# Masked attention on TensorE: filling the two score units of a pair block by block, and writing masks ahead of scores

## The chip, the cores and the metric

The kernel runs on all 8 cores of one Trainium2 chip. Each core takes two of the 16 batches and works alone: nothing is exchanged between cores. The metric is the device time of the slowest core in microseconds (us). Of the engines, TensorE (PE; its weight loads are PEld in the profile) multiplies, VectorE (DVE) reduces, ScalarE (ACT) computes exponentials and copies, GpSimd (POOL) masks and adds, and SyncE (SP) issues most transfers. PSUM, the memory that TensorE writes, has eight banks of 128 partitions by 512 fp32 columns.

## What is computed

```
xn = layernorm(x)                                    # x: (16, 512, 128)
q, k, v = xn @ Wq, xn @ Wk, xn @ Wv                  # 16 heads of 8
a = softmax(where(causal, q @ k.T / sqrt(8), -inf))  # per head, 512 x 512
s = (a @ v) @ Wout
g = silu(ffn(xn))                                    # silu(xn@Wg) * (xn@Wu) @ Wd, int weights / 127
out = x + s * g
```

## The kernel before, in words

A core's heads are cut into 8 **quarters** n (4 per batch, 4 heads each). Attention of a quarter has two passes over its scores.

*Pass 1* finds an upper bound of the scores of each query. It has 5 **row tiles** per quarter (TILES; one or two blocks of 64 queries, 512 score columns or fewer), 40 in all. A tile fills the two PSUM banks of `s1[0]` or `s1[1]` in turn: `side` 0 one bank, `side` 1 the other. Side s uses the rows 64s to 64s+63 of the PE array (its contraction is 64 deep), and the two matmuls d = 0, 1 of a side use the left and right 64 columns. Scores are L746; a mask of -3e38 on the diagonal blocks is added by a small identity matmul, L754, after them. VectorE takes the maxima (L571) and thereby frees the banks. The maxima go through a small matmul (`mx`, L708), a ScalarE copy and a transfer back to `stack`, so that pass 2's scores come with the maximum subtracted.

*Pass 2* makes 10 **units** per quarter (UNITS), 80 in all, at L785. Unit n.i belongs to pair r = i // 2 and side i % 2, so that the units of a pair differ only in the array rows that they use. PASS2 lists the blocks of each pair: one of 512 columns for r = 0 and 1, blocks of 384 and 128 columns for r = 2 and 3, two of 256 for r = 4. Each block is two matmuls (h = 0, 1: the two 64-column halves of the array). A unit fills one bank, mostly one of the ring of three (`s2`), ScalarE takes the exponential of the bank (L522, 128x512) and so frees it, and GpSimd zeroes what lies above the diagonal (L414) once both units of a pair are exponentiated. Pair 7.3 alone is masked by TensorE (L793); of the other `!m` tags in the order none stands on an odd unit, where the code looks for it. Then the **attend** matmuls (L816, fp32, four 32-column tiles) multiply by v; a quarter has four.

What runs in which order is written by hand: `ORDER_TEXT` is one list of words (`row`, `key` for a unit of pass 2, `at`, `mx`, `ev`, `on`, ...), and every engine walks it. Words that need a bank take the next of the ring (`mx` and `on` too), and TensorE waits (`await_free`) until the bank's last reader is done: `exp_done` for a unit, `s1_red` for a row tile, `mT_out` for an `mx`. TensorE's instruction stream is one; an instruction's wait holds up all that is issued behind it.

In `pass1` the side that goes first alternates: side 1 first in the 14 tiles that stand after an odd number of units.

Of the kernel before, what the change touches and what calls it, by code (L numbers as in the profile page):

```python
# [2 lines left out]

# [11 lines left out]
BATCHES, L, D, H = 16, 512, 128, 16  # L15
# [6 lines left out]
QUARTERS = 4  # L22
N_Q = NB * QUARTERS
# [5 lines left out]
G = 64  # L29
# [10 lines left out]
RING = 3  # L40
# [30 lines left out]
up1.2 row row lo1.1!p down0 mx row tab down1 row mid1.1 row down2@o key row key key row key mx key key row key  # L71
key row key key at row key key row key row at at mx key key row key at key key row row key key at key row key
key at mx row key key key at row key at ev row key key on row key key row at key key key row at mx at key row
key key row key at at row key key key row at row key key at at mx key ev!v key wo row key row key!m key on key
key row at row row key!m key oT at mx row key!m key row key at at key row key key at key key key out@a0 key
key!m at at mx key key!m key key!m at key key ev!v key at key!m key key!m at key key!m at key key!m at key!m key
key at at at on ev at ev on@b1 on@a1 oT oT@b0 out@b1 out
"""


# [3 lines left out]
READER = {}  # L84
# [34 lines left out]
HATS_BEFORE, KEYS_BEFORE = before("hat"), before("key")  # L119


def masked_by_pe(n, r):
    return READER.get(("key", UNITS * n + 2 * r + 1)) == "m"


def masks_until(n, r):
# [2 lines left out]
               if not masked_by_pe(q, k))  # L129


LAST_ROW = max(k for k, (name, _) in enumerate(ORDER) if name[0] == "row")


def make_banks():

    bank_of, before, last, turn = {}, {}, {}, 0
    for name, where in ORDER:
        if not where:
            continue  # L140
        if where == "r":
            where, turn = f"r{turn % RING}", turn + 1
        bank_of[name] = where
        before[name] = [last[w] for w in ((where + "0", where + "1") if name[0] == "row" else (where,)) if w in last]
        for w in ((where + "0", where + "1") if name[0] == "row" else (where,)):
            last[w] = name
    return bank_of, before, last


BANK, IN_BANK_BEFORE, LAST_IN_BANK = make_banks()  # L150


def build(nc, x, wq, wk, wv, wout, wg, wu, wd, out):
    ctx = ExitStack()
    with ctx:
        def sb(name, shape, dt=F32):
            return ctx.enter_context(nc.sbuf_tensor(name, shape, dt))

        def pb(name, banks=1):
            return ctx.enter_context(nc.psum_tensor(name, [128, banks, 512], F32))  # L160

        def sem(name):
# [21 lines left out]
        stack = [sb(f"stack{b}", [128, 2 * SL, L], BF16) for b in range(NB)]  # L184
# [8 lines left out]
        oT = [sb(f"oT{b}", [128, L]) for b in range(NB)]  # L193
# [7 lines left out]
        s1 = [pb(f"s1_{n}", 2) for n in range(2)]  # L201
# [3 lines left out]
        bank = {"a0": s1[0][:, 0, :], "a1": s1[0][:, 1, :], "b0": s1[1][:, 0, :], "b1": s1[1][:, 1, :],  # L205
                "o": ov, **{f"r{n}": s2[n][:, 0, :] for n in range(RING)}}
# [3 lines left out]
        late_ready = sem("late_ready")  # L210
# [322 lines left out]
        def _(dve):  # L533
# [86 lines left out]
            for k, (name, _) in enumerate(ORDER):  # L620
# [27 lines left out]
        def _(pe):  # L648
            mm = nc.tensor.matmul
# [10 lines left out]
            def await_free(name):  # L660
                for held in IN_BANK_BEFORE[name]:
                    pe.wait_ge(*read_out(held))
# [64 lines left out]
                                  start=True, stop=True)  # L727
                    last.then_inc(full[kind], 1)

            def pass1(n, t):  # L730
                b, g = divmod(n, QUARTERS)
                m = N_T * n + t
                if m == 0:
# [4 lines left out]
                await_free(("row", m))  # L738
                groups, chunks = TILES[t]
                cols = [0, *itertools.accumulate(G * (group + 1) for group in groups)]  # L740

                def scores(k, side):
                    rows = slice(G * side, G * side + G)
                    for d in range(2):
                        slot = 2 * g + d
                        mm(s1[m % 2][G * d:G * d + G, side, cols[k]:cols[k + 1]],  # L746
                           stack[b][rows, 2 * slot, G * groups[k]:G * groups[k] + G],
                           stack[b][rows, 2 * slot + 1, 0:G * (groups[k] + 1)], start=k == 0, stop=False, skip_group_check=True)

                def mask(side):  # L750
                    rows = slice(G * side, G * side + G)
                    for d in range(2):
                        at = s1[m % 2][G * d:G * d + G, side, :].rearrange("p (n c) -> p n c", c=G)[:, chunks, :]
                        last = mm(at, ident_b[rows, rows], diag[rows, 0:len(groups), :], start=False, stop=True,  # L754
                                  skip_group_check=True)
                    return last


                sides = (1, 0) if KEYS_BEFORE["row", m] % 2 else (0, 1)
                if READER.get(("row", m)) == "w":  # L760
                    for side in sides:
                        for k in range(len(groups)):
                            scores(k, side)
                        last = mask(side)
                else:
                    for k in range(len(groups)):
                        for side in sides:
                            scores(k, side)
                    for side in sides:
                        last = mask(side)  # L770
                last.then_inc(s1_full, 1)

            def pass2(n, i):
                r, side = divmod(i, 2)
                b, g = divmod(n, QUARTERS)
# [4 lines left out]
                dst = bank[BANK["key", m]]  # L780
                rows = slice(G * side, G * side + G)
                for d, j, col in PASS2[r]:
                    slot = 2 * g + d
                    for h in range(2):
                        last = mm(dst[G * h:G * h + G, col:col + L - 128 * j],  # L785
                                  stack[b][rows, 2 * slot + 1, 128 * j + G * h:128 * j + G * h + G],
                                  stack[b][rows, 2 * slot, 128 * j:L], start=not masked_by_pe(n, r) or col == 0, stop=not masked_by_pe(n, r),
                                  skip_group_check=True)
                if masked_by_pe(n, r):
                    pe.wait_ge(late_ready, 3)  # L790
                    for d, j, col in PASS2[r]:
                        for h in range(2):
                            last = mm(dst[G * h:G * h + G, col:col + G * h + G], ident_b[rows, rows], late[rows, G - G * h:2 * G],  # L793
                                      start=False, stop=True, skip_group_check=True)
                last.then_inc(s2_full, 1)

            def attend(n, i):
                j, q0, q1 = ATTENDS[i]
# [26 lines left out]
            for name, _ in ORDER:  # L825
# [4 lines left out]
                elif name[0] == "at":  # L830
                    n, i = divmod(name[1], N_A)
# [36 lines left out]
```

## Time and profile before

| | us |
|---|---|
| median of 3 runs | 99.21 (98.94 to 100.33) |
| the profiled execution | 99.09 |
| span of its slowest core (core 6) | 97.4 (all cores 96.0 to 97.4) |
| outside the span | 1.7 |

Busy shares of the span: PE 93%, DVE 69%, ACT 64%, POOL 50%; PE's weight loads 52%. The granted clock of TensorE was full on five cores and 0.99 on three, core 6 among them. In time the span has three parts: up to 36.6 us projections, feed-forward and the first row tiles; from 36.6 us (unit 0.0) to 88.1 us (the last exponential) the attention stream; then the tail. A busy TensorE is not TensorE at its peak: two, or four, small matmuls run at once in different parts of the array, and the ends are modelled. Starts are the better guide.

### The profile page before, as it was taken

The numbers are of one execution on the slowest core, as the hardware profiler recorded it, in microseconds if no ns is written. First come the engines' busy times: TensorE is split into PE (matmuls) and PEld (weight loads), VectorE is DVE, ScalarE is ACT, GpSimd is POOL, SyncE is SP. The second block draws the span as 40 slices with busy tenths as digits, with TensorE's granted clock in tenths as the row PEclk, the third lists the DMA queues.
The fourth block names the chain that finished last, engine by engine and source line by source line (L and its number), as shares of the span: only waits on it lengthen the run. The fifth ranks groups of instructions, "written<-read, shape, count | busy, mean of one in ns | idle before, by whom it ended". The sixth has DMA issues, their size and how long they took to land.

```text
span 97.4 us, 2985 instructions; the slowest of 8 cores (96.0 to 97.4 us)
## 1 busy us (share of the span) xinstructions
PE 90.2 (93%) x1150; PEld 50.6 (52%) x1150; DVE 67.5 (69%) x138; ACT 62.7 (64%) x128; POOL 48.8 (50%) x102
## 2 busy tenths in 40 slices
PE   4999799999999998999999999999999999999860
PEld 2668344454649883534444646466453632346540
DVE  4584894626899499999879898999999322001660
ACT  0414349567441669977979779687589898993310
POOL 7704307999999116563654354536414547442000
PEclk9999999999999999999999999999999999999997
DMA  0983001244424413224231420000000020000003
GB/s 14 229 212 110 0 0 27 54 110 96 98 68 97 111 34 82 66 57 108 58 85 36 103 66 3 7 0 3 7 0 10 0 86 25 7 0 0 0 0 108
DMA packets 7581, 5.30 MB, mean 54 GB/s; under 512 B 1552, under 2 KB 7312, under 8 KB 7568
## 3 DMA queue, kind: packets, MB, share of 16 engines
q1 hardware_dynamic: 6048, 4.13, 17.6%
q10 hardware_dynamic: 1520, 0.98, 3.8%
q8 instruction: 9, 0.15, 0.7%
q14 instruction: 4, 0.03, 0.1%
HBM read 1.38 MB, written 0.52 MB: 20 GB/s over the span
## 4 chain that ended last, share of the span: by engine, by line
PE 81%; ACT 10%; DVE 4%; issue 2%; POOL 1%; POOLq 0%
PE ov L816 18%; PE s L785 13%; PE s L694 10%; ACT probs L522 9%; PE s L746 8%; PE ov L824 8%; PE s L714 5%; PE s L701 5%; PE s L679 3%; PE s L685 2%; PE s L726 2%; PE s L754 2%; PE ov L701 2%; PE s L657 1%; DVE y_sb L613 1%
## 5 line engine op out<-in xcount | busy, mean ns | idle before, releaser
L571 DVE TENSOR_REDUCE rowmax<-s 128x2 f32<-128x1024 f32 (+3 forms) x64 | 44.7, 753 | 5.7 <-PE s L754 5.4
L522 ACT ACTIVATE probs<-s 128x512 f32<-128x512 f32 x80 | 41.6, 604 | 6.9 <-PE s L785 6.5
L414 POOL TENSOR_SCALAR_AFFINE_SELECT probs<-probs 128x256 f32<-128x256 f32 (+1 forms) x54 | 23.3, 445 | 23.0 <-ACT probs L522 22.8
L785 PE MATMUL s<-stack 64*64 64x384 bf16 (+3 forms) x256 | 22.6, 305 | 0.8 <-ACT probs L522 0.5
L816 PE MATMUL ov<-probs,v_cols 128*32 128x512 f32 (+3 forms) x256 | 22.2, 442 | 0.0
L746 PE MATMUL s<-stack 64*64 64x320 bf16 (+7 forms) x256 | 16.2, 291 | 0.2
L785 PEld LDWEIGHTS s<-stack 64*64 64x64 bf16 x256 | 9.0, 105 | 11.3 <-ACT probs L522 6.3
L746 PEld LDWEIGHTS s<-stack 64*64 64x64 bf16 x256 | 7.0, 105 | 9.0 <-DVE rowmax L571 4.8
L754 PE MATMUL s<-diag,ident_b 64*64 64x128 bf16 (+1 forms) x160 | 10.4, 206 | 0.0
L824 PE MATMUL ov<-ident 128*128 128x256 bf16 x46 | 8.0, 357 | 1.4 <-POOL ident L362 1.4
L816 PEld LDWEIGHTS ov<-probs,v_cols 128*32 128x32 f32 x256 | 5.8, 108 | 6.5 <-issue 5.3
L601 DVE RECIPROCAL rden<-s 128x32 f32<-128x32 f32 (+1 forms) x5 | 1.6, 314 | 8.9 <-PE s L714 8.8
L402 POOL TENSOR_TENSOR hT<-hT,gate_s 128x512 f32<-128x512 f32 x6 | 7.5, 1269 | 0.0
L824 PEld LDWEIGHTS ov<-ident 128*128 128x128 bf16 x46 | 5.7, 126 | 3.4 <-POOL ident L362 1.4
L754 PEld LDWEIGHTS s<-diag,ident_b 64*64 64x64 bf16 x160 | 6.0, 107 | 1.1
L694 PE MATMUL s<-xT,wg_f 128*128 128x512 f32 x12 | 6.2, 602 | 0.0
L694 PE MATMUL s<-xT,wu_f 128*128 128x512 f32 x10 | 5.1, 611 | 0.6 <-DVE xT L584 0.6
L392 POOL MEMSET v_cols<- 128x2048 f32 x2 | 3.6, 1810 | 4.0 <-DVE x_hat L284 4.0
L714 PE MATMUL s<-ident,o_ev 128*128 128x72 f32 x32 | 4.6, 280 | 0.3 <-ACT o_ev L458 0.2
L714 PEld LDWEIGHTS s<-ident,o_ev 128*128 128x128 f32 x32 | 3.9, 191 | 1.5 <-issue 1.1
L701 PE MATMUL s<-wd_f,hT 128*128 128x128 f32 x36 | 4.5, 281 | 0.0
L458 ACT ACTIVATE hT<-s 128x512 f32<-128x512 f32 x5 | 3.0, 597 | 2.2 <-PE s L694 2.1
(94 smaller groups left out, 93.4 us busy)
## 6 DMA issues: line engine op xcount, KB each, us to landing
stack<-parts SPq DMA_DIRECT2D x48, 64.0 KB, 2.0
x_nat<-in_x SPq DMA_DIRECT2D x1, 256.0 KB, 6.6
stack<-mT_sb SPq DMA_DIRECT2D x16, 4.0 KB
y<-y_sb SPq DMA_DIRECT2D x1, 256.0 KB, 2.3
wg_int<-in_wg ACTq DMA_DIRECT2D x1, 192.0 KB, 3.8
wu_int<-in_wu ACTq DMA_DIRECT2D x1, 192.0 KB, 5.6
wd_int<-in_wd ACTq DMA_DIRECT2D x1, 192.0 KB, 6.2
x_nat<-in_x SPq DMA_DIRECT2D x1, 128.0 KB, 2.6
```

The source lines that it names most:

```text
L402: nc.gpsimd.tensor_tensor(hT[b][:, c, :], hT[b][:, c, :], gate_s[b][:, c, :], ALU.mult).then_inc(h_done, 1)
L414: nc.gpsimd.affine_select(out=part, in_=part, compare_op=ALU.is_ge, fill=0.0, base=0, pattern=[[0, part.shape[1]], [1, 128]], channel_mult ...
L522: nc.scalar.activation(probs[n % 2][:, i, :], bank[BANK["key", m]], ACT.Exp, scale=float(E) ** -0.5).then_inc(exp_done, 1)
L571: last = nc.vector.tensor_reduce(rowmax[:, n % 2, :, group], s1[m % 2][:, :, col:col + width], AXIS_X, ALU.max)
L694: mm(dst, w[:, 128 * c:128 * c + 128], xT[b][:, :], start=True, stop=True).then_inc(full[kind], 1)
L701: last = mm(dst[:, 128 * t:128 * t + 128], hT[part][:, c, 128 * t:128 * t + 128], wd_f[:, c, :], start=c == 0, stop=c == HC - 1)
L714: last = mm(dst[:, ON * t:ON * t + ON], o_ev[half % 2][:, 128 * t:128 * t + 128], used_rows, start=True, stop=True)
L746: mm(s1[m % 2][G * d:G * d + G, side, cols[k]:cols[k + 1]], stack[b][rows, 2 * slot, G * groups[k]:G * groups[k] + G], stack[b][rows, 2 * ...
L754: last = mm(at, ident_b[rows, rows], diag[rows, 0:len(groups), :], start=False, stop=True, skip_group_check=True)
L785: last = mm(dst[G * h:G * h + G, col:col + L - 128 * j], stack[b][rows, 2 * slot + 1, 128 * j + G * h:128 * j + G * h + G], stack[b][rows, ...
L816: last = mm(ov[32 * c:32 * c + 32, q0:q1], v_cols[b][:, j, f, sub, c, :], probs[n % 2][:, 2 * r + side, col:col + q1 - q0], start=sub == 0 ...
L824: mm(ov[:, 0:256], halves[:, 0:128], halves, start=True, stop=True)
```

## The change

Pass 2: 18 of the 40 pairs, those whose two `key` words stand next to each other in the order, get the tag `!j`. `pass2` then waits for the banks of both units, and writes block by block: block 0 of side 0, block 0 of side 1, then block 1 of either. The 18 pairs are 1.0, 5.0 and 7.0 (r = 0, named by quarter and r), 3.1 and 5.1 (r = 1), 0.2, 2.2 and 6.2, 0.3, 1.3, 4.3 and 5.3 (384 and 128 columns), 0.4, 1.4, 3.4, 4.4, 5.4 and 7.4 (256 and 256). Pass 1: the masks are written first (`start=True`) and the scores are added, and side 0 is always first. A mode in which a row tile's side is made between the blocks of a unit (`h`) and a wider ring (`wide`) are written but no word uses them. The word `wo`, which no engine acts on, is gone. The order of the words, the banks and the count of instructions are as before; only TensorE's order and waits differ.

```diff
-mx key key key row ...
+mx key!j key row ...
 def masked_by_pe(n, r):
-    return READER.get(("key", UNITS * n + 2 * r + 1)) == "m"
+    return "m" in READER.get(("key", UNITS * n + 2 * r + 1), "")
...
             def pass2(n, i):
...
+                if side == 1 and "j" in READER.get(("key", m - 1), ""):
+                    return
...
-                await_free(("key", m))
...
+                units = [i, i + 1] if "j" in READER.get(("key", m), "") else [i]
+                for unit in units:
+                    await_free(("key", UNITS * n + unit))
+                for c, entry in enumerate(PASS2[r]):
+                    last = [products(n, unit, entry) for unit in units]
...
                 if masked_by_pe(n, r):
+                    last = [mask_unit(n, unit) for unit in units]
+                for mine in last:
+                    mine.then_inc(s2_full, 1)
...
             def pass1(n, t):
...
-                sides = (1, 0) if KEYS_BEFORE["row", m] % 2 else (0, 1)
...
-                    for k in range(len(groups)):
-                        for side in sides:
-                            scores(k, side)
-                    for side in sides:
-                        last = mask(side)
+                    for side in range(2):
+                        mask(n, t, side)
+                    for k in range(len(TILES[t][0])):
+                        for side in range(2):
+                            last = scores(n, t, k, side)
                 last.then_inc(s1_full, 1)
```

On TensorE, in quarter 0, between the `mx` of quarter 1 and the first attend: units 0.4 and 0.5 (banks s_2 and s_0), a row tile, units 0.6 and 0.7. Before:

```order
L785 MATMUL s_2<-stack 64x384 [waits exp_done]
L785 MATMUL s_2<-stack 64x384
L785 MATMUL s_2<-stack 64x128 x2
L785 MATMUL s_0<-stack 64x384 [waits exp_done]
L785 MATMUL s_0<-stack 64x384
L785 MATMUL s_0<-stack 64x128 x2
L746 MATMUL s_0<-stack 64x384 [waits s1_red]
L746 MATMUL s_0<-stack 64x384 x3
L746 MATMUL s_0<-stack 64x128 x4
L754 MATMUL s_0<-diag,ident_b 64x2x64 x4
L785 MATMUL s_1<-stack 64x384 [waits mT_out1]
```

And of the change at the same place:

```order
L798 MATMUL s_2<-stack 64x384 [waits exp_done]
L798 MATMUL s_2<-stack 64x384
L798 MATMUL s_0<-stack 64x384 x2
L798 MATMUL s_2<-stack 64x128 x2
L798 MATMUL s_0<-stack 64x128 x2
L755 MATMUL s_0<-diag,ident_b 64x2x64 [waits s1_red]
L755 MATMUL s_0<-diag,ident_b 64x2x64 x3
L764 MATMUL s_0<-stack 64x384 x4
L764 MATMUL s_0<-stack 64x128 x4
L798 MATMUL s_1<-stack 64x384 [waits exp_done,mT_out1]
```

The second `exp_done` wait has moved ahead of the first unit's matmuls and absorbed that unit's own; the third pair here gets two different waits at its head, where its first unit had one.

On TensorE, in quarter 0, units 0.8 and 0.9 (two blocks of 256 each) and the first attend. Before:

```order
L785 MATMUL s_0<-stack 64x256 [waits exp_done]
L785 MATMUL s_0<-stack 64x256 x3
L785 MATMUL s_1<-stack 64x256 [waits exp_done]
L785 MATMUL s_1<-stack 64x256 x3
L816 MATMUL ov<-probs,v_cols 32x512 [waits masked,g2_done,v_out]
```

And of the change:

```order
L798 MATMUL s_0<-stack 64x256 [waits exp_done]
L798 MATMUL s_0<-stack 64x256
L798 MATMUL s_1<-stack 64x256 x2
L798 MATMUL s_0<-stack 64x256 x2
L798 MATMUL s_1<-stack 64x256 x2
L854 MATMUL ov<-probs,v_cols 32x512 [waits masked,g2_done,v_out]
```

The blocks of the two sides alternate, and nothing of unit 0.8 is issued before unit 0.9's bank is free.

## Rows read from the trace of the kernel before

**Rows 1.** The page's chain that ended last: shares of the span by engine
```profile
PE 81%; ACT 10%; DVE 4%; issue 2%; POOL 1%; POOLq 0%
```
**Rows 2.** All waits: engine and line, what it waited for, us in total, times, longest
```profile
ACT probs L522 <- PE s L785: 6.5, 13, 1.1
PEld s L785 <- ACT probs L522: 6.3, 17, 0.8
```
**Rows 3.** Timeline, 85.9 to 86.5: start us, us, engine, line, operation, count
```profile
86.00 0.16 PEld L785 LDWEIGHTS s<-stack 64*64 64x64 bf16 x8 [0.41 <-ACT probs L522]
86.19 0.17 PEld L793 LDWEIGHTS s<-late,ident_b 64*64 64x64 bf16 x4
```
**Rows 4.** Timeline of PE around units 0.4 and 0.5
```profile
39.28 0.35 PE L746 MATMUL s<-stack 64*64 64x384 bf16 x2
39.36 0.22 PE L785 MATMUL s<-stack 64*64 64x128 bf16 x2
39.42 0.33 PE L746 MATMUL s<-stack 64*64 64x384 bf16 x4
...
39.58 0.22 PE L746 MATMUL s<-stack 64*64 64x128 bf16 x2
```
**Rows 5.** Timeline of PE's weight loads at units 0.5 and 0.9, then the attend
```profile
39.17 0.14 PEld L785 LDWEIGHTS s<-stack 64*64 64x64 bf16 x4 [0.35 <-ACT probs L522]
...
40.76 0.14 PEld L785 LDWEIGHTS s<-stack 64*64 64x64 bf16 x4
41.09 0.16 PEld L816 LDWEIGHTS ov<-probs,v_cols 128*32 128x32 f32 x8 [0.20 <-issue]
```
**Rows 6.** Timeline of ACT, narrow windows: exponentials of units 0.3 to 0.6
```profile
38.50 0.62 ACT L522 ACTIVATE probs<-s 128x512 f32<-128x512 f32 x1
...
39.14 0.59 ACT L522 ACTIVATE probs<-s 128x512 f32<-128x512 f32 x1
...
39.63 0.59 ACT L522 ACTIVATE probs<-s 128x512 f32<-128x512 f32 x1
...
40.12 1.08 ACT L522 ACTIVATE probs<-s 128x512 f32<-128x512 f32 x2
```
**Rows 7.** A row tile that had two waits: its releaser and its first matmul
```profile
41.90 0.55 DVE L571 TENSOR_REDUCE rowmax<-s 128x2 f32<-128x384 f32 x1
...
42.60 0.37 PE L746 MATMUL s<-stack 64*64 64x512 bf16 x1
```
**Rows 8.** Quarter 1: exponentials of 1.4 and 1.6; load of 1.9
```profile
45.70 0.59 ACT L522 ACTIVATE probs<-s 128x512 f32<-128x512 f32 x1
...
46.65 0.62 ACT L522 ACTIVATE probs<-s 128x512 f32<-128x512 f32 x1
...
47.32 0.11 PEld L785 LDWEIGHTS s<-stack 64*64 64x64 bf16 x2
```
**Rows 9.** Quarter 4: exponentials of 4.4, 4.6, 4.7; loads of 4.8 and 4.9
```profile
65.38 0.59 ACT L522 ACTIVATE probs<-s 128x512 f32<-128x512 f32 x1
...
66.34 0.62 ACT L522 ACTIVATE probs<-s 128x512 f32<-128x512 f32 x1
...
66.81 0.63 ACT L522 ACTIVATE probs<-s 128x512 f32<-128x512 f32 x1
...
67.56 0.15 PEld L785 LDWEIGHTS s<-stack 64*64 64x64 bf16 x8
```
**Rows 10.** Quarter 5: copy of oT; exponentials 5.2 to 5.4; load of 5.7
```profile
71.19 0.61 ACT L458 ACTIVATE oT<-s 128x512 f32<-128x512 f32 x1
...
72.19 1.57 ACT L522 ACTIVATE probs<-s 128x512 f32<-128x512 f32 x3 [0.26 <-PE s L785]
...
73.86 0.14 PEld L785 LDWEIGHTS s<-stack 64*64 64x64 bf16 x4
```
**Rows 11.** Quarter 2: a row tile after a stall, and the unit behind it
```profile
50.27 0.41 PE L746 MATMUL s<-stack 64*64 64x448 bf16 x8
...
50.57 0.38 PE L785 MATMUL s<-stack 64*64 64x512 bf16 x2
```

More of the change, by code:

```diff
@@ L1 @@
-import itertools
 from contextlib import ExitStack
@@ L129, in masks_until @@
                if not masked_by_pe(q, k))
+assert not any(name[0] == "key" and name[1] % 2 and "j" in tag for name, tag in READER.items())
+assert not any("h" in READER.get(("key", m), "") and "j" in READER.get(("key", m - m % 2), "") for m in range(UNITS * N_Q))
+assert len(SIDE_BESIDE) == sum("h" in tag for name, tag in READER.items() if name[0] == "key")
 LAST_ROW = max(k for k, (name, _) in enumerate(ORDER) if name[0] == "row")
 def make_banks():
-    bank_of, before, last, turn = {}, {}, {}, 0
-    for name, where in ORDER:
+    bank_of, before, last, turn, late_turn, wide = {}, {}, {}, 0, 0, False
+    for k, (name, where) in enumerate(ORDER):
+        if name[0] == "wide":
+            assert k > LAST_ROW
+            wide = True
         if not where:
             continue
-        if where == "r":
+        if where == "r" and wide:
+            ring = [f"r{(turn + n) % RING}" for n in range(RING)] + ["a0", "a1", "b0", "b1"]
+            where, late_turn = ring[late_turn % len(ring)], late_turn + 1
+        elif where == "r":
             where, turn = f"r{turn % RING}", turn + 1
@@ L737, in pass1, with mask @@
                     pe.wait_ge(stack_in[b][g], 16 * len(PAIRS))
-                await_free(("row", m))
+                await_free(("row", N_T * n + t))
+            def mask(n, t, side):
                 groups, chunks = TILES[t]
[L740 to L756, printed above, removed]
-                sides = (1, 0) if KEYS_BEFORE["row", m] % 2 else (0, 1)
@@ L760, in pass1 @@
-                if READER.get(("row", m)) == "w":
-                    for side in sides:
-                        for k in range(len(groups)):
-                            scores(k, side)
-                        last = mask(side)
-                else:
-                    for k in range(len(groups)):
-                        for side in sides:
-                            scores(k, side)
-                    for side in sides:
-                        last = mask(side)
-                last.then_inc(s1_full, 1)
+                rows = slice(G * side, G * side + G)
@@ new lines, in one_side, with pass1 @@
+            def one_side(n, t, side):
+                mask(n, t, side)
+                for k in range(len(TILES[t][0])):
+                    last = scores(n, t, k, side)
+                return last
+            def pass1(n, t):
+                m = N_T * n + t
+                if m in SIDE_BESIDE:
+                    last = one_side(n, t, 1 - SIDE_BESIDE[m])
+                else:
+                    begin_tile(n, t)
+                    for side in range(2):
+                        mask(n, t, side)
+                    for k in range(len(TILES[t][0])):
+                        for side in range(2):
+                            last = scores(n, t, k, side)
+                last.then_inc(s1_full, 1)
@@ new lines, in products @@
+            def products(n, i, entry):
+                r, side = divmod(i, 2)
+                b, g = divmod(n, QUARTERS)
+                d, j, col = entry
+                slot = 2 * g + d
+                dst = bank[BANK["key", UNITS * n + i]]
+                rows = slice(G * side, G * side + G)
+                alone = not masked_by_pe(n, r)
+                for h in range(2):
+                    last = mm(dst[G * h:G * h + G, col:col + L - 128 * j],
+                              stack[b][rows, 2 * slot + 1, 128 * j + G * h:128 * j + G * h + G],
+                              stack[b][rows, 2 * slot, 128 * j:L], start=alone or col == 0, stop=alone, skip_group_check=True)
+                return last
@@ new lines, in mask_unit @@
+            def mask_unit(n, i):
+                r, side = divmod(i, 2)
+                dst = bank[BANK["key", UNITS * n + i]]
+                rows = slice(G * side, G * side + G)
+                pe.wait_ge(late_ready, 3)
+                for d, j, col in PASS2[r]:
+                    for h in range(2):
+                        last = mm(dst[G * h:G * h + G, col:col + G * h + G], ident_b[rows, rows], late[rows, G - G * h:2 * G],
+                                  start=False, stop=True, skip_group_check=True)
+                return last
```

56 lines of the change are left out of this document (29 added, 27 removed).

## The prediction

> **What bounds the kernel now.** I read the chain of waits first. TensorE holds 81% of it, ScalarE 10% [rows 1], so time is won or lost in TensorE's stream, and ScalarE matters where TensorE stands at one of its banks. The list of all waits says how often: TensorE's weight loads for units waited 17 times for an exponential, 6.3 us in all, and ScalarE waited 13 times for units, 6.5 us [rows 2]. Each waits for the other in turn: with three ring banks, little is filled ahead.
>
> Then the timelines, for how TensorE runs units that are adjacent. This decides what interleaving is worth. Unit 7.7 (side 1) has blocks of 384 and 128 columns and four mask matmuls behind them; unit 7.8 (side 0) is issued after all that. Yet all eight unit weight loads, the four of 7.8 among them, start from 86.00 on, and the first mask load only at 86.19 [rows 3]. In quarter 0, the row tile behind unit 0.5 (side 1) begins on side 0 at 39.28, ahead of unit 0.5's own second block at 39.36 [rows 4]. So the two row halves of the array run as two streams here: what is issued later for one side overtakes what queues for the other. Only a wait holds up both, since issue is in order.
>
> **The change, part by part.** *Interleaving, taken alone.* Were the array strictly in order, sequential blocks would hide only the middle of a pair: 384 against nothing, 128 beside 384, 128 against nothing. A block of 384 takes 0.16 us to the next start, from 39.42 to 39.58 [rows 4]; 256 columns by proportion 0.11. Interleaving would give that back once in each of 13 pairs: seven with 384 and 128, six with 256 and 256, 7 x 0.16 + 6 x 0.11 = 1.78 us. By the two streams of [rows 3, 4] both sides run side by side already, and I take 0; 1.78 stays as the other bound. The five pairs of one 512 block don't change their order at all.
>
> On this the Trainium skill says, in "TensorE: Matmul & The Clock Gate", Part 3, The mechanism, that only weight loads are pulled ahead, while matmuls start and end strictly in the order of the program. By that rule the whole 1.78 us would be there to win; [rows 4] has matmuls starting in another order, so here the trace doesn't agree with it.
>
> *The moved wait.* A joined pair starts when the later of its banks is free; its first unit used to start earlier. TensorE's end of the pair doesn't move by that, since the second unit started at that moment before. But the first unit's exponential can start only 0.46 us after the common start: unit 0.5's load at 39.17, its exponential at 39.63 [rows 5, 6]. Where ScalarE has other work for that long nothing is lost; where not, all following exponentials slip, banks come free later, and TensorE stands at the next pair. Pair by pair:
>
> Quarter 0, pairs 0.2, 0.3, 0.4: the three stand in a row, and an `mx` holds the third bank during the first. Exponential 0.3 ends at 38.50 + 0.62 = 39.12, which frees 0.5's bank, so the pair starts at 39.17, as 0.5 did [rows 5, 6]. Exponential 0.4 goes from 39.14 to 39.63 and ends at 40.22 (0.59 long). That frees the bank of 0.7, and the next pair would start at 40.27. It has two different waits at its head, which must be handled one after the other. The nearest row: a row tile with two waits began its matmuls at 42.60, 0.15 after its releaser's end, 41.90 + 0.55 = 42.45 [rows 7], against 0.05 for one wait. I add 0.09: start 40.36. Exponential 0.6 comes 0.43 later (0.03 less than 0.46, since no gap follows a start that was loaded ahead), at 40.79 instead of 40.12 [rows 6], and ends at 41.38; pair 0.4 starts at 41.43, where unit 0.9 started at 40.76 [rows 5]. The attend behind it follows at the same distance: 0.67 late. If the second wait costs nothing, 0.60. What is late next: the attend at 41.09 started with all its masks ready ("issue" is all it waited for [rows 5]), and behind it come a row tile, and VectorE, idle for it. So the 0.67 passes on.
>
> Quarter 1, pairs 1.3 and 1.4: exponential 1.4 ends at 46.29; common start 46.34; exponential 1.6 at 46.80 instead of 46.65, +0.15 [rows 8]. Unit 1.9 waits for its end, so its start of 47.32 slips equally. An attend follows: +0.14.
>
> Quarter 2, pair 2.2: two different waits at its head, +0.09, less the gap of 0.03 that such a start saves: +0.07. ScalarE is busy meanwhile.
>
> Quarter 4, pairs 4.3 and 4.4: exponential 4.4 ends at 65.97, the pair starts at 66.02, exponential 4.6 at 66.48 instead of 66.34, so 4.7's end moves from 67.44 to 67.58 [rows 9]. The pair 4.8, 4.9 needs that bank: 67.64 instead of 67.56: +0.08. Other work of TensorE hides the rest.
>
> Quarter 5, pairs 5.1 and 5.3: unit 5.3's bank held oT, copied until 71.80 [rows 10]. Joined and with two waits, both units start about 71.95; exponential 5.2 0.42 later (one block), 72.37 instead of 72.19. The end of exponential 5.4, 73.76, becomes 73.94, and pair 5.3 starts at 73.99, where unit 5.7's load stood at 73.86 [rows 10]. The attend behind: +0.13.
>
> The other eight pairs cost nothing by the same reading: in six (1.0, 3.1, 3.4, 5.0, 5.4, 7.0) both banks were free before TensorE came to the pair, and in two (6.2 and 7.4) ScalarE still has other exponentials for that long. If that cover were gone, each would cost up to 0.49, the step from one exponential to the next. Sum: 0.67 + 0.14 + 0.07 + 0.08 + 0.13 = 1.09 us.
>
> *Masks first, sides always 0, 1.* Same matmuls, same columns. With two streams the order of the sides is free. After a stall the first matmul leaves a gap: the tile with 448 + 64 score and 128 mask columns took 50.27 to 50.57, 0.30 us, where 640 columns at the full clock (2.4 GHz) need 0.267 [rows 11]. A mask of 128 columns ahead hides that gap, 0.03 us; a mask of 64 columns (single-block tiles) is too short and opens one of about the same size. Three tiles of a quarter win, one or two lose; counting that only stalled starts on the path matter, I take -0.15 us, between -0.4 (18 tiles of quarters 2 to 7 at 0.03, less some) and +0.2.
>
> **Sum.** 99.09 (profiled execution: span 97.4 plus 1.7 around it) + 1.09 - 0.15 = 100.03. The median of the runs lies 0.12 above that execution, so I say 100.1 us: about 1% slower. Removal of `wo` and of one semaphore step per pair costs and gives nothing that a row shows.
>
> **Rivals.**
> 1. *TensorE's order matters after all* (faster). If overtaking is shallow, and the rows above are favourable places, up to 1.78 us come back: 97.3 with no delay from waits, 98.4 with all of it. For it: I looked at few places of overtaking, and a full stream may leave less room for it. Against: [rows 3], where four loads are overtaken. Faster by over 2% (under 97.2) it becomes only if masks first gives its best too.
> 2. *The delays are absorbed.* VectorE's wait or other cover swallows quarter 0's 0.67: 99.4; with all gone and masks first at its best, 98.9. For it: TensorE waits for other things often. Against: the attend at 41.09 waited for issue alone.
> 3. *ScalarE becomes the bound* (slower). Exponentials start before the one ahead ends: from 39.14 to 39.63 is 0.49, an exponential is 0.59 [rows 6]. If each joined pair breaks this overlap, 0.10 each for 18 pairs, and the three pairs of quarter 0 cost a whole step of 0.49 more, that is 1.8 + 0.5 = 2.3 above my sum's other terms: up to 102.3; with half of it, 101.2. It decides from the point where ScalarE has less than 0.46 us of work at a pair's start, in more than the five places that I counted.
>
> **How the numbers follow.** My case, 99.6 to 100.7 (the pair term from 0.7 to 1.4, masks first -0.15): chance 0.60. Absorbed, 98.9 to 99.6: 0.16. In order, 97.0 to 98.9: 0.12, of it 0.04 below 97.2. ScalarE bound, 100.7 to 102.3: 0.12, of it 0.08 above 101.2. The range 98.9 to 101.1 leaves out the faster rival and most of the slower: about 0.2. Two per cent, which is about what a measurement of this kernel can tell from no change, lie at 97.2 and 101.2: faster 0.04, within 0.88, slower 0.08.
>
> **What would show it.** Right: in quarter 0, ScalarE idle before exponential 0.4 by about 0.4 us, exponential 0.6 at about 0.67 later than before, the first attend as late; the waits of ScalarE for units above 6.5 us; nearly the same distance between first and last matmul of a pair. Wrong: the first attend at 41.1 or earlier; pairs 1.3 and 4.3 shorter by 0.16 from start to end; VectorE's row tiles starting earlier although units start later.

## The result and the profile after

| | before | after |
|---|---|---|
| median of 4 runs, us | 99.58 (98.94 to 100.33) | 102.03 (101.89 to 103.07) |
| profiled execution, us | 99.09 | 101.94 |
| its span by core, us | 96.0 to 97.4 | 97.8 to 100.2 |

After over before is 1.029, 95% interval 1.024 to 1.035: slower, by about three times what I forecast, and outside the range of 98.9 to 101.1. Of the experiments, times are compared for the second set alone, since in the first set some cores of every kernel, that of before too, ran at a granted clock of 0.81 in nearly every execution.

Lines move: units are L798, row scores L764, masks L755, attends L854, exponentials L533, row maxima L582. The page (core 2): span, busy share of TensorE in 40 slices, its granted clock, the chain.

```profile
span 100.2 us, 3000 instructions; the slowest of 8 cores (97.8 to 100.2 us)
...
PE   4998899999999995699799999998999989999860
...
PEclk9999999999999999769999999999999999999997
...
PE 77%; ACT 13%; DVE 4%; issue 3%; POOL 1%; POOLq 0%
```

ScalarE's share of the chain rose from 10% to 13% and TensorE's fell from 81% to 77% [rows 1]. In the 16th and 17th slice (2.5 us each, from 37.6 on) TensorE is busy 5 and 6 tenths, and in the 17th and 18th its granted clock is 7 and 6 tenths. All waits of the same core:

```profile
PEld s L798 <- ACT probs L533: 9.4, 23, 1.0
...
ACT probs L533 <- PE s L798: 8.3, 15, 1.5
```

TensorE's waits for exponentials grew from 6.3 to 9.4 us [rows 2], ScalarE's for units from 6.5 to 8.3. What the cores add to that, span and mean granted clock:

```profile
core 2: 100.2 us, clock 0.978
core 3: 98.8 us, clock 1.000
...
core 6: 99.5 us, clock 0.975
```

Spans begin at different points on each core. So for each core I take the *stream*: from the start of the first row tile's first matmul to the start of the last matmul, 1.04 us behind the start of the last group of eight (the output's). Core 3 kept its clock. Its rows in the kernel before are these. After the first matmul come weight loads of seven attends: the first attend of quarters 0 and 1, the third attend of quarter 1 (it stands behind pair 2.2 in the order, and so shows quarter 2's delay), and the first attend of quarters 4, 5, 6 and 7. Last is the output's group:

```profile
21.32 0.41 PE L746 MATMUL s<-stack 64*64 64x512 bf16 x4
...
40.15 0.16 PEld L816 LDWEIGHTS ov<-probs,v_cols 128*32 128x32 f32 x8 [0.20 <-issue]
...
46.71 0.16 PEld L816 LDWEIGHTS ov<-probs,v_cols 128*32 128x32 f32 x8 [0.20 <-POOL probs L414]
...
50.31 0.16 PEld L816 LDWEIGHTS ov<-probs,v_cols 128*32 128x32 f32 x8 [0.20 <-issue]
...
67.10 0.16 PEld L816 LDWEIGHTS ov<-probs,v_cols 128*32 128x32 f32 x8
...
73.25 0.16 PEld L816 LDWEIGHTS ov<-probs,v_cols 128*32 128x32 f32 x8 [0.20 <-issue]
...
80.42 0.16 PEld L816 LDWEIGHTS ov<-probs,v_cols 128*32 128x32 f32 x8 [0.20 <-DVE o_ev L266]
...
85.85 0.16 PEld L816 LDWEIGHTS ov<-probs,v_cols 128*32 128x32 f32 x8 [0.20 <-issue]
...
91.73 1.31 PE L726 MATMUL s<-wo_sb,oT 128*128 128x128 f32 x8
```

And of the kernel after, core 3, the same places, with the loads of quarter 0's and quarter 1's joined pairs between them (39.01, 40.20, 41.38; 47.06, 48.24):

```profile
22.03 0.22 PE L755 MATMUL s<-diag,ident_b 64*64 64x64 bf16 x4
...
39.01 0.17 PEld L798 LDWEIGHTS s<-stack 64*64 64x64 bf16 x8 [0.95 <-ACT probs L533]
...
40.20 0.17 PEld L798 LDWEIGHTS s<-stack 64*64 64x64 bf16 x8 [0.74 <-issue]
...
41.38 0.17 PEld L798 LDWEIGHTS s<-stack 64*64 64x64 bf16 x8 [0.74 <-ACT probs L533]
41.75 0.16 PEld L854 LDWEIGHTS ov<-probs,v_cols 128*32 128x32 f32 x8 [0.20 <-issue]
...
47.06 0.17 PEld L798 LDWEIGHTS s<-stack 64*64 64x64 bf16 x8 [0.66 <-ACT probs L533]
48.24 0.17 PEld L798 LDWEIGHTS s<-stack 64*64 64x64 bf16 x8 [0.50 <-ACT probs L533]
48.61 0.16 PEld L854 LDWEIGHTS ov<-probs,v_cols 128*32 128x32 f32 x8 [0.20 <-issue]
...
52.30 0.16 PEld L854 LDWEIGHTS ov<-probs,v_cols 128*32 128x32 f32 x8 [0.20 <-issue]
...
69.30 0.16 PEld L854 LDWEIGHTS ov<-probs,v_cols 128*32 128x32 f32 x8
...
75.66 0.16 PEld L854 LDWEIGHTS ov<-probs,v_cols 128*32 128x32 f32 x8 [0.20 <-issue]
...
82.74 0.16 PEld L854 LDWEIGHTS ov<-probs,v_cols 128*32 128x32 f32 x8 [0.20 <-DVE o_ev L277]
...
88.26 0.16 PEld L854 LDWEIGHTS ov<-probs,v_cols 128*32 128x32 f32 x8 [0.20 <-issue]
...
94.14 1.32 PE L737 MATMUL s<-wo_sb,oT 128*128 128x128 f32 x8
```

The first row is 0.71 later (22.03 against 21.32), an offset of the recording. Less that offset, the attends are late by 0.89, 1.19, 1.28, 1.49, 1.70, 1.61 and 1.70 us, and the last group by 1.70. So without any fall of the clock the change costs 1.70 us (stream 71.45 to 73.16), where I had summed 1.09 for the pairs and -0.15 for the masks.

The rest is the clock. Two windows of three to four us each, columns: busy time and count of PE, PEld, DVE, ACT, POOL, then the granted clock, DMA share, GB/s. Core 2, whose clock fell:

```profile
38.00:41.10 3.10, 1.64 (x43) 0.95 (x41) 3.10 (x6) 2.53 (x7) 1.12 (x3) 1.00 0.35 81
41.10:44.50 3.40, 2.93 (x28) 0.83 (x32) 1.32 (x3) 1.90 (x4) 1.87 (x5) 0.51 0.38 90
```

and core 3, whose clock did not:

```profile
38.00:41.10 3.10, 1.58 (x41) 0.92 (x41) 3.10 (x7) 2.53 (x6) 1.26 (x4) 1.00 0.29 69
41.10:44.50 3.40, 2.87 (x54) 1.11 (x58) 2.53 (x4) 2.90 (x7) 2.12 (x7) 1.00 0.41 99
```

At 0.51 core 2 got 28 matmuls through in the second window, core 3 54. The clock is at its lower level, 1.2 GHz, for 3.4 us, on cores 0, 2 and 6; their streams are 74.27, 74.40 and 74.31 us, those of the other five 73.14 to 73.21. Of the 2.85 us between the profiled executions the slowest core's stream makes 2.93 (71.47 to 74.40): 1.70 waits and 1.24 clock.

### The profile page after: what moved, and what is told of

It is laid out like the page before. It is cut to its first block, busy times and chain, and to the rows that moved or that the text cites. A ratio compares the mean times of both kernels' runs of the same rounds, so it can differ in the third digit from the quotient of the medians.

```text
span 100.2 us, 3000 instructions; the slowest of 8 cores (97.8 to 100.2 us)
## 1 busy us (share of the span) xinstructions
PE 90.7 (91%) x1150; PEld 49.4 (49%) x1150; DVE 67.6 (67%) x138; ACT 63.5 (63%) x128; POOL 49.0 (49%) x102
## 4 chain that ended last, share of the span: by engine, by line
PE 77%; ACT 13%; DVE 4%; issue 3%; POOL 1%; POOLq 0%
PE ov L854 18%; PE s L798 13%; ACT probs L533 12%; PE s L705 10%; PE ov L862 8%; PE s L764 6%; PE s L712 4%; PE s L725 3%; PE s L755 3%; PE s L690 3%; PE s L696 2%; PE s L737 2%; PE ov L712 2%; PE s L668 1%; PE ov L690 1%
## 5 line engine op out<-in xcount | busy, mean ns | idle before, releaser
L582 DVE TENSOR_REDUCE rowmax<-s 128x2 f32<-128x1024 f32 (+3 forms) x64 | 44.7, 753 | 8.4 <-PE s L764 8.1
L533 ACT ACTIVATE probs<-s 128x512 f32<-128x512 f32 x80 | 42.1, 599 | 9.1 <-PE s L798 8.3
L798 PE MATMUL s<-stack 64*64 64x256 bf16 (+3 forms) x256 | 21.2, 311 | 3.3 <-ACT probs L533 2.7
L854 PE MATMUL ov<-probs,v_cols 128*32 128x512 f32 (+3 forms) x256 | 23.1, 456 | 0.0
L764 PE MATMUL s<-stack 64*64 64x320 bf16 (+7 forms) x256 | 15.4, 285 | 0.0
L798 PEld LDWEIGHTS s<-stack 64*64 64x64 bf16 x256 | 8.2, 107 | 14.5 <-ACT probs L533 9.4
L755 PE MATMUL s<-diag,ident_b 64*64 64x128 bf16 (+1 forms) x160 | 10.7, 218 | 0.2
L755 PEld LDWEIGHTS s<-diag,ident_b 64*64 64x64 bf16 x160 | 5.6, 107 | 9.5 <-issue 4.6
L854 PEld LDWEIGHTS ov<-probs,v_cols 128*32 128x32 f32 x256 | 5.8, 109 | 7.1 <-issue 6.3
L764 PEld LDWEIGHTS s<-stack 64*64 64x64 bf16 x256 | 7.2, 107 | 0.6 <-issue 0.2
```

The lines of the kernel that those rows point to most:

```text
L533: nc.scalar.activation(probs[n % 2][:, i, :], bank[BANK["key", m]], ACT.Exp, scale=float(E) ** -0.5).then_inc(exp_done, 1)
L582: last = nc.vector.tensor_reduce(rowmax[:, n % 2, :, group], s1[m % 2][:, :, col:col + width], AXIS_X, ALU.max)
L764: last = mm(s1[(N_T * n + t) % 2][G * d:G * d + G, side, col:col + width], stack[b][rows, 2 * slot, G * groups[k]:G * groups[k] + G], stac ...
L798: last = mm(dst[G * h:G * h + G, col:col + L - 128 * j], stack[b][rows, 2 * slot + 1, 128 * j + G * h:128 * j + G * h + G], stack[b][rows, ...
L854: last = mm(ov[32 * c:32 * c + 32, q0:q1], v_cols[b][:, j, f, sub, c, :], probs[n % 2][:, 2 * r + side, col:col + q1 - q0], start=sub == 0 ...
```

## The experiments

Streams below are in us, of cores at full clock whose unit 0.0 did not wait for a late transfer, unless said otherwise. *Parts* are: first row tile to exponential 0.0; from there to the first attend; from there to the last matmul. Before: 71.45 to 71.47 on all eight cores, parts 14.80 / 4.04 / 52.62. After: 73.16, parts 14.80 / 4.92 / 53.43.

**First set, e1 to e4: the parts of the change.**

*e1_masks*, the kernel before with masks first and sides 0, 1 alone:

```diff
-                sides = (1, 0) if KEYS_BEFORE["row", m] % 2 else (0, 1)
...
+                sides = (0, 1)
+                for side in sides:
+                    mask(side)
+                for k in range(len(groups)):
                     for side in sides:
-                        last = mask(side)
+                        last = scores(k, side)
```

> The kernel before with one part of the change alone: pass 1's masks ahead of its scores and side 0 always first; no pair is joined. Measured on a core at full clock, from the first row-tile matmul to the last matmul, the kernel before takes 71.46 us and the changed one 73.15. If masks first is neutral, as my working had it (two streams, gaps of 0.03 us won and lost), this kernel takes 71.3 to 71.5 there and the time is within 0.5% of before. If the mask order carries part of the loss (a rival), it takes over 71.7.

Measured: 71.46 to 71.51 on the six cores at full clock, parts 14.80 / 4.04 / 52.62. This part of the change is worth nothing; my -0.15 was wrong, and 0 lies within my bounds of -0.4 and +0.2.

*e2_seq*, the changed kernel with each pair's units one after the other, behind the common wait:

```diff
+                last = [[products(n, unit, entry) for entry in PASS2[r]][-1] for unit in units]
                 for c, entry in enumerate(PASS2[r]):
-                    last = [products(n, unit, entry) for unit in units]
```

> The changed kernel, with both waits of a joined pair still ahead, but the blocks of the two units in sequence again (all of side 0, then all of side 1). If the two row halves run as separate streams, interleaving is worth nothing and this kernel takes what the changed one takes, 73.15 us (within 0.1) from the first row tile to the last matmul at full clock. If TensorE starts matmuls strictly in the order of the program (rival), it is up to 1.8 us longer than the changed kernel, about 74.9.

Measured: 73.18 (parts 14.80 / 4.93 / 53.45), against 73.16. The pair 0.3 of e2 on core 2, eight matmuls of which the first four are all unit 0.6's, in the timeline of PE:

```profile
39.20 0.42 PE L798 MATMUL s<-stack 64*64 64x384 bf16 x8 [0.49 <-ACT probs L533]
```

and the same pair of the changed kernel on its core 1, blocks interleaved:

```profile
39.22 0.41 PE L798 MATMUL s<-stack 64*64 64x384 bf16 x8 [0.50 <-ACT probs L533]
```

The two orders take the same time, 0.42 and 0.41. Strictly in order the first would have needed 0.16 more by my own working. The Trainium skill ("TensorE: Matmul & The Clock Gate", Part 3, The mechanism) has matmuls start and end strictly in the program's order; for starts on two row halves neither [rows 4] nor these two runs agree.

*e3_onewait*, the changed kernel; ahead of a pair, waits on the same semaphore are merged into one for the larger count, waits on different ones stay:

```diff
+                        need[id(ready)] = (ready, max(count, need.get(id(ready), (0, 0))[1]))
+                for ready, count in need.values():
+                    pe.wait_ge(ready, count)
...
-                for unit in units:
-                    await_free(("key", UNITS * n + unit))
+                await_all([("key", UNITS * n + unit) for unit in units])
```

> The changed kernel, with the two waits of a joined pair on the same semaphore merged into one for the later count; what is waited for is the same. Theory: the second wait is a separate instruction ahead of the first weight load and costs 0.09 us at each joined pair that stands at its bank, ten of them, also where both waits are on the exponentials: 0.9 us less the three pairs whose two waits are on different semaphores, so 72.4 to 72.7 us from first row tile to last matmul at full clock (changed: 73.15). Pair 1.3 starts 0.05 us after exponential 1.4 ends instead of 0.14. Rival: the wait's place alone costs all of it, and the merged wait changes nothing (73.1).

Measured: 72.47 and 72.51 (parts 14.81 / 4.74 / 52.92 to 52.96), 0.65 to 0.69 less than after; core 7's clock fell (73.70), and core 0 waited for a late transfer and fell for 6.8 us (75.57). Here is its core 1, at the places shown of core 3 above:

```profile
21.32 0.22 PE L764 MATMUL s<-diag,ident_b 64*64 64x64 bf16 x4
...
40.87 0.16 PEld L862 LDWEIGHTS ov<-probs,v_cols 128*32 128x32 f32 x8 [0.20 <-issue]
...
46.10 0.14 PEld L807 LDWEIGHTS s<-stack 64*64 64x64 bf16 x8 [0.60 <-ACT probs L533]
...
47.20 0.14 PEld L807 LDWEIGHTS s<-stack 64*64 64x64 bf16 x8 [0.35 <-ACT probs L533]
47.54 0.16 PEld L862 LDWEIGHTS ov<-probs,v_cols 128*32 128x32 f32 x8 [0.20 <-POOL probs L425]
...
51.23 0.16 PEld L862 LDWEIGHTS ov<-probs,v_cols 128*32 128x32 f32 x8 [0.20 <-issue]
...
68.07 0.19 PEld L862 LDWEIGHTS ov<-probs,v_cols 128*32 128x32 f32 x8
...
74.32 0.16 PEld L862 LDWEIGHTS ov<-probs,v_cols 128*32 128x32 f32 x8 [0.20 <-issue]
...
81.47 0.16 PEld L862 LDWEIGHTS ov<-probs,v_cols 128*32 128x32 f32 x8 [0.20 <-DVE o_ev L277]
...
86.90 0.16 PEld L862 LDWEIGHTS ov<-probs,v_cols 128*32 128x32 f32 x8 [0.20 <-issue]
```

Here the offset to the kernel before is 0.00, so the attends are late by 0.72, 0.83, 0.92, 0.97, 1.07, 1.05 and 1.05. And why: exponential 1.4, whose end frees the bank, on after's core 3 and on this core,

```profile
46.35 0.59 ACT L533 ACTIVATE probs<-s 128x512 f32<-128x512 f32 x1
```

```profile
45.46 0.59 ACT L533 ACTIVATE probs<-s 128x512 f32<-128x512 f32 x1
```

It ends at 46.94 and at 46.05. With two waits the load starts 0.12 after (47.06), with one 0.05 (46.10); and the next pair's load follows 1.18 after the first (48.24) in the one and 1.10 (47.20) in the other. Two waits on one semaphore cost as much as on two: e3's pair 0.3 keeps its two waits on different semaphores, and on core 1 its load starts 0.11 after exponential 0.4 ends (39.29 to 39.40), while the merged pairs 0.2 and 0.4 start 0.05 after their releasers. After's core 3 lists what stands between: a separate semaphore instruction of TensorE (EVENT_SEMAPHORE, L673, the line of the wait in `await_free`) from 46.98 to 47.03, just ahead of the load at 47.06. Ahead of e3's load at 46.10 there is none. The Trainium skill ("Perfetto Trace Analysis", Identifying Dependency Chains) says that an instruction which waits on several engines may have semaphore instructions ahead of it; this trace has one also where a single engine, ScalarE, is awaited twice.

*e4_filler*, the changed kernel with extra copies of the first unit's first block between the two waits of pairs 0.2, 0.3 and 0.4 (the same values, written twice more before the real ones; 12 matmuls added), so that TensorE works while it would wait:

```diff
                     await_free(("key", UNITS * n + unit))
+                    if n == 0 and i in (4, 6, 8) and unit == i:
+                        for _ in range(2):
+                            products(n, unit, PASS2[r][0])
```

> The changed kernel, with extra work: in quarter 0's joined pairs 0.2, 0.3 and 0.4 TensorE writes the first block of the first unit two more times as soon as that unit's bank is free, while it waits for the second bank (12 extra matmuls in all; the final write overwrites them). Theory on the clock: three of eight cores of the changed kernel fell to half clock for 3.4 us soon after quarter 0's stalls, which cost them 1.1 us; with the stalls partly filled no core, or fewer cores, fall, and the slowest core's span comes down from 100.2 to about 98.9, the time to about 101. Rival: the fall has another cause; as many cores fall as before, and the time is that of the changed kernel or up to 0.2 us more.

Measured: 72.88 to 72.92 (parts 14.80 / 4.65 / 53.43) on five cores, none of whose clocks fell. The filler stands between the two waits, so neither comes second: on core 1 the three pairs start 0.05 after the exponential that frees their bank (39.04, 40.14 and 41.24 behind 38.99, 40.09 and 41.19). That is 0.27 below after's second part, three times 0.09. TensorE's longest stall there is 0.47, and the five cores have it busy for 2.55 to 2.81 of 3.10 us from 38.0 on. A sixth core (6) waited 1.6 us longer for a transfer and fell to 1.2 GHz for 6.8 us (76.63). In the one execution of this kernel in which no core ran at 0.81 the lowest mean clock is 0.993 and the time 100.42 us, against 101.89 to 103.07 for after; e3's one such execution had four cores at 0.982 or less and took 103.21.

**Second set, e5 to e8, on another chip with the kernel before beside them (median 100.90).** Here the places that wait were taken apart. In the table that sets the order, `key!j` joins a pair.

*e5_no_q0*, the changed kernel without joining pairs 0.2, 0.3, 0.4:

```diff
-up1.2 row row lo1.1!p down0 mx row tab down1 row mid1.1 row down2@o key row key key row key mx key!j key row
-key!j key row key!j key at row key!j key row key row at at mx key key row key at key!j key row row key!j key at
+up1.2 row row lo1.1!p down0 mx row tab down1 row mid1.1 row down2@o key row key key row key mx key key row
+key key row key key at row key!j key row key row at at mx key key row key at key!j key row row key!j key at
```

> The changed kernel without the joining of quarter 0's three pairs (0.2, 0.3, 0.4); the other 15 stay joined. Theory: these three carry 0.87 us of the 1.69 by which the stream from the first row tile to the last matmul grew at full clock, and their stalls are what lets TensorE's clock fall. So the stream takes 72.3 us (changed: 73.15, before: 71.46), and no core falls to half clock in mid-stream (changed: three of eight, 1.1 us each). Rival on the clock: cores fall as before, at another place.

Measured: 102.10 us, ratio 1.018 [1.011, 1.025]; stream 72.27 to 72.29 (parts 14.80 / 4.04 / 53.43), after's less the 0.88 of quarter 0. The five cores in time kept their clock, one of them 0.4 us late (72.67); the three that fell (2, 4 and 5) all waited for a late transfer, which I had not reckoned with.

*e6_free*, joined are only the six pairs that I had held to be free, 1.0, 3.1, 3.4, 5.0, 5.4 and 7.0 (one of seven changed lines of the table):

```diff
-key!j key row key!j key at row key!j key row key row at at mx key key row key at key!j key row row key!j key at
+key key row key key at row key!j key row key row at at mx key key row key at key key row row key key at
```

> The changed kernel with only the six pairs joined whose banks were both free when TensorE came (1.0, 3.1, 3.4, 5.0, 5.4, 7.0), two of which interleave blocks. Theory: a moved wait that is already over costs nothing and interleaving gives nothing, so the stream takes 71.4 to 71.6 us and the time is that of before within 0.5%. Rival: joining has a cost of its own per pair (0.09 each for the second wait instruction, 0.5 in all: 72.0), or interleaving gains where nothing is waited for (0.1 per pair of 3.4 and 5.4: 71.2).

Measured: 101.23 us, ratio 1.009 [1.004, 1.015]; but stream 71.46, parts 14.80 / 4.04 / 52.62, as before on every core in time. Those six pairs are free. One late core that fell (73.80) is the slowest. The time is not the "within 0.5%" that I expected; the medians of all executions are 0.3% apart (101.23 and 100.90), and cores fell about as often as in the kernel before (14 of 80 against 25 of 148, counted as below).

*e8_q0only*, joined are only 0.2, 0.3 and 0.4:

```diff
-key!j key row key!j key at row key!j key row key row at at mx key key row key at key!j key row row key!j key at
+key!j key row key!j key at row key key row key row at at mx key key row key at key key row row key key at
```

> The changed kernel with quarter 0's three pairs alone joined. Theory: stream 72.3 us on cores that keep their clock, and some of the eight cores fall to half clock at about 40 us, for 3.4 us, at 1.1 us each, as in the changed kernel. Rival on the clock: no core falls, because the fall needs the stalls of quarter 1 too.

Measured: 102.75 us, ratio 1.026 [1.015, 1.037]; stream 72.35 (14.80 / 4.92 / 52.62) on the one core in time that kept its clock. The other two in time (4 and 7) fell: 73.58 and 73.50. The three pairs alone bring 0.89 of waits, and the clock.

*e7_dedupe*, the kernel before with merged waits wherever a matmul awaited the same semaphore twice (38 of the 40 row tiles did):

```diff
             def await_free(name):
+                need = {}
                 for held in IN_BANK_BEFORE[name]:
-                    pe.wait_ge(*read_out(held))
+                    ready, count = read_out(held)
+                    need[id(ready)] = (ready, max(count, need.get(id(ready), (0, 0))[1]))
+                for ready, count in need.values():
+                    pe.wait_ge(ready, count)
```

> The kernel before, without the change, where TensorE's repeated wait is merged: a row tile has two banks with the same last reader, and waits for it twice (38 of 40 tiles). What is waited for is the same. Theory: each doubled wait costs 0.09 us where TensorE stands at it; the trace of before has some 8 to 15 such places, of which about half are on the path, so the stream takes 70.6 to 71.1 us instead of 71.46, and the kernel is 0.4 to 0.9% faster than before. Rival: VectorE, which is busy nearly all through that part, sets the pace there, and it is 71.4.

Measured: 100.70 us, ratio 1.003 [0.997, 1.008]; stream 71.18 (14.71 / 4.04 / 52.43), 0.28 less than before on the five cores in time, a little above the 70.6 to 71.1 that I expected. It shows the price of the second wait in the kernel before as well, but not in the time of the slowest core, which on this chip had a late transfer. Core 3, where unit 0.0 starts:

```profile
37.70 0.11 PEld L789 LDWEIGHTS s<-stack 64*64 64x64 bf16 x2 [1.69 <-DMA stack<-mT_sb]
```

**The clock over all profiles.** Counted are the cores of the profiled executions outside the 0.81 of the first set, and as fallen those at 0.5 between unit 0.0 and the last matmul; "in time" means that the first part was 14.7 to 15.2 us (late ones 15.9 to 16.7).

| | in time | of them fell | late | of them fell |
|---|---|---|---|---|
| pairs 0.2 to 0.4 not joined (before, e1, e5, e6, e7) | 30 | 0 | 8 | 6 |
| joined (after, e2, e3, e8) | 20 | 9 | 6 | 5 |
| joined, with filler (e4) | 5 | 0 | 1 | 1 |

On cores in time a fall of 3.4 us costs 1.1 to 1.3 us; on late ones it is 0.8 to 1.2, worked out as the stream less the lateness and less that kernel's stream at full clock.

The mean clock of each core is on record for the other executions too. In the profiles it is 0.983 or less on every core that fell and 0.988 or more on every other, and no execution of any kernel has a value between. Counted by it are all cores above 0.95 of all executions on the first set's chip, late ones among them:

| first set | e1 (not joined) | before | e2 (joined) | e3 (joined) | e4 (joined, with filler) |
|---|---|---|---|---|---|
| cores | 26 | 32 | 30 | 18 | 30 |
| of them fell | 0 | 3 | 16 | 8 | 2 |

In the second set 24 of 32 fell in e8 (the three pairs alone) and 8 of 32 in e5 (all but them). Of after's own four executions it was 15 of 32.

## Why the prediction was wrong

**The miss, by terms.** The profiled execution took 101.94 us where my sum said 100.03. The pairs' waits cost 1.70 instead of 1.09, masks first 0 instead of -0.15, and the clock 1.24 instead of nothing: 2.00 more, of which the time shows 1.91. With the waits as measured and no fall of the clock the time would be about 100.8 (99.09 + 1.70), within my range. So what took the time out of the range is the clock, which the sum put at nothing without a reason. The second wait is the other step that failed.

**What bounds the kernel, two streams, interleaving at 0.** Right. e2 gives 73.18 against 73.16; the rival of a strictly ordered TensorE falls.

**The moved wait: mechanism right, size too small.** ScalarE stood 0.47 us before exponential 0.4, where I had said about 0.4, as after's core 3 shows with the two exponentials that start the next pair:

```profile
39.49 0.60 ACT L533 ACTIVATE probs<-s 128x512 f32<-128x512 f32 x1 [0.47 <-PE s L798]
...
40.67 0.60 ACT L533 ACTIVATE probs<-s 128x512 f32<-128x512 f32 x1
```

Exponential 0.6 starts at 40.67, where before's core 3 has it at 39.17; less the offset of 0.71 that is 0.79 later, forecast 0.67:

```profile
39.17 0.59 ACT L522 ACTIVATE probs<-s 128x512 f32<-128x512 f32 x1
```

The step that failed in the waits is "It has two different waits at its head, which must be handled one after the other": I charged the 0.09 only where a pair's two waits are on different semaphores. Every joined pair has two waits, and each second one costs it where TensorE stands at the pair (in e6, where both banks are free, it costs nothing). My own row could have told me: the row tile of [rows 7] is one of the 38 whose two waits are on the same semaphore, `s1_red`. I also set 0.15, which is to the first matmul, against 0.05, which is to the load. Its load, core 6 of before, starts 0.12 after 42.45:

```profile
42.57 0.14 PEld L746 LDWEIGHTS s<-stack 64*64 64x64 bf16 x2 [0.22 <-issue]
```

I had also written that the count of instructions stays as it is. It does not: a core has 2985 before and 3000 after, and the 15 more are all semaphore instructions of TensorE (EVENT_SEMAPHORE, 139 and 154; in e3 143, in e7 108). At the load the second wait is thus 0.07, as in after (0.12 against 0.05); the attends slip by about 0.09 for each. By place, in us of added delay at the attends (after's and e3's rows against those of before):

| | forecast | after | e3, one wait per semaphore |
|---|---|---|---|
| quarter 0, pairs 0.2 to 0.4 | 0.67 | 0.89 | 0.72 |
| quarter 1, 1.3 and 1.4 | 0.14 | 0.30 | 0.11 |
| quarter 2, 2.2 | 0.07 | 0.09 | 0.09 |
| quarter 4, 4.3 and 4.4 | 0.08 | 0.23 | 0.07 |
| quarter 5, 5.1 and 5.3 | 0.13 | 0.26 | 0.16 |
| quarter 6, 6.2 | 0 | 0.05 | 0.05 |
| quarter 7, 7.4 | 0 | 0.10 | 0.01 |
| given back between them | 0 | -0.22 | -0.16 |
| sum | 1.09 | 1.70 | 1.05 |

From quarter 4 on, a row's delay is counted from the delay left after what was given back: 0.03 before quarter 4, 0.05 before 5, 0.14 before 6 in after (0.02, 0.06 and 0.08 in e3). With the second wait of the same semaphore gone, each term is within 0.05 of the forecast. That is the test of the step: 0.65 of the 1.70 us is the second wait on the same semaphore. That pairs 6.2 and 7.4 have cover and cost nothing missed by 0.05 and 0.10; 7.4's is the second wait again (0.01 in e3).

**Masks first at -0.15.** Wrong, it is 0 (e1), so the gap of 0.03 that I read from one tile did not add up on the path.

**No term for the clock.** This is the largest part of the miss. The forecast took the clock as given. Three stalls in a row, of 0.95, 0.74 and 0.74 us ahead of the loads at 39.01, 40.20 and 41.38, leave TensorE busy for 1.58 of 3.10 us, where in the kernel before it was busy for 2.74 in the same place:

```profile
37.30:40.40 3.10, 2.74 (x53) 1.58 (x57) 3.10 (x7) 3.10 (x8) 1.63 (x5) 1.00 0.29 68
```

What follows is a matter of chance per core: 9 of 20 fell. But the time is that of the slowest of eight, so one is enough for the whole 1.24 us. That the three pairs are the cause is shown by e8 (they alone, 2 of 3 fell) against e5 and e6 (without them, 0 of 11 in time); that it is TensorE's idleness by e4, where filler matmuls between the same waits left 0 of 5 in time. Five cores alone would be weak, since at 9 in 20 none would fall one time in 20; over all executions on that chip it is 2 of 30 with filler against 16 of 30 in e2. One of these 2 is the late core of e4's profile, and the other has its span (101.0 against 101.1 us). The Trainium skill tells of such a case ("TensorE: Matmul & The Clock Gate", Part 1, A second HAM failure mode: psum-queue depth-cycling): TensorE idling briefly between groups of matmuls, bank after bank, swings the clock. The trace agrees, with its granted 0.51.

**Rivals.** In order: fell with e2. Absorbed: fell, the first attend was 0.89 late. ScalarE as the bound gave 101.2 to 102.3, and the time lay there, but not by its mechanism: exponentials inside a pair still start 0.49 us apart or less while the one ahead runs (40.67 and 41.16 on core 3, worked out from the timeline), and what was long was the wait ahead of each pair. My range ended at 101.1 because its upper end summed the same terms; neither the second wait everywhere (+0.65) nor the clock (+1.24) was in it.

**What stays open.** How much idling it takes for the clock to fall, and why a core with the same stalls keeps it, no run tells; nor why the transfer of the maxima came late on some cores.

## What to carry to other kernels

Before you join two pieces of work under one wait, read when each of the two was free: where the engine that reads them has no other work, the whole distance goes into its chain, and each further wait ahead of TensorE, when it stands there, added some 0.09 us here, even on a semaphore that is awaited already; merge those into one wait for the larger count. When several new stalls come to stand within a few microseconds on TensorE, charge a fall of the clock too (here 1.24 us, on 9 of 20 cores), and charge it in full if the time is that of the slowest core. The order of a pair's matmuls on its two row halves made no difference here (0.02 us in the whole stream).

## What the runs showed of the hardware

- A second wait ahead of a weight load costs 0.07 to 0.09 us when TensorE stands, also when both waits name one semaphore (load 0.12 after its releaser's end against 0.05, with a semaphore instruction of 0.05 us in between). Removed where a joined pair awaits one semaphore twice: -0.65 us; from the row tiles of the kernel before: -0.28 us.
- Matmuls on the two row halves of the array that are issued one after the other run side by side: 0.42 us for eight in one order, 0.41 in the other.
- TensorE's clock fell from 2.4 to 1.2 GHz for 3.4 us after three stalls of 0.74 to 0.95 us each, on 9 of 20 cores, and with filler matmuls in the stalls (longest 0.47 us) on 0 of 5; after an added wait of 1.1 to 1.9 us for a transfer it fell on 12 of 15 cores, 6 of 8 in kernels without those stalls.
